# First lane turn ahead of part of the loads, triangle weights made in depthwise, halved steps at the image ends

## What was changed

In depthwise SyncE issues `turned(0)` after quads 2 to 4, ahead of the loads of quads 5 to 7 and of the second taps; quads 8 to 10 and the two small inputs of the near sum follow `turned(1)`. The loads and the arithmetic of the triangle's weights go from mix to depthwise, the arithmetic from VectorE to GpSimd, with the LSTM's biases loaded there too. The group matrix is made once, in depthwise, and kept. In the triangle the layer norm's root runs in two halves, the first two gate tiles of the next image are made before the transposes back, ScalarE makes two more input tiles ahead of the squares, and each outer product waits for its own quarter. At the LSTM's start the second tile and the residual rows are loaded after the group norm.

```diff
-def stage_depthwise(nc, x_quads, x_near, taps, kga, coef0, hf, raw, gsum):
+def stage_depthwise(nc, x_quads, x_near, taps, kga, coef0, hf, raw, gsum, group, tri, lstm_bias, biases):
...
+        for k in range(4):
+            tri_loads.append((lstm_bias[:, k:k + 1], biases[k].rearrange("a h -> h a")))
...
                 load_v(0)
                 for q in range(2, 5):
                     load_x(q)
-                load_v(1)
+                turned(0)
                 for q in range(5, STARTS[2]):
                     load_x(q)
-                sp.dma_start(ga[:, :], kga.rearrange("c i j -> c (i j)")).then_inc(near_in, 16)
-                sp.dma_start(pat[:, :, :], x_near).then_inc(near_in, 16)
+                load_v(1)
                 store_coef(0)
-                turned(0)
-                for q in range(STARTS[2], RING):
-                    load_x(q)
                 for q in range(QUADS):
                     if q < LAST:
                         turned(q + 1)
+                    if q == 0:
+                        for n_ in range(STARTS[2], RING):
+                            load_x(n_)
+                        sp.dma_start(ga[:, :], kga.rearrange("c i j -> c (i j)")).then_inc(near_in, 16)
+                        sp.dma_start(pat[:, :, :], x_near).then_inc(near_in, 16)
                     if q + RING < QUADS:
                         sp.wait_ge(xn_done, B * (q + 1))
                         load_x(q + RING)
@@ -594,6 +535,13 @@
                     if q + 2 < QUADS:
                         sp.wait_ge(val_done, GROUP * (q + 1))
                         load_v(q + 2)
+                    for dst, src in tri_loads[2 * (q - 2):2 * (q - 1)] if q >= 2 else ():
+                        sp.dma_start(dst, src).then_inc(tri_in, 16)
+                    if q == QUADS - 3:
+                        sp.wait_ge(tri_step, 3)
+                        sp.dma_start(tri.pbias[0:1, :, :], bh[:, :, :]).then_inc(tri_moved, 16)
+                        sp.dma_start(tri.pbias[1:2, :, :], bl[:, :, :]).then_inc(tri_moved, 16)
+                sp.wait_ge(tri_moved, 32)
                 sp.wait_ge(coef_stored, 16 * GROUPS)
 
             @block.gpsimd
...
+                def tri_weights(part):
+
+                    if part == 0:
+                        pool.wait_ge(tri_in, 16 * len(tri_loads))
+                        nc.gpsimd.tensor_scalar(b32[:, :, :], b32[:, :, :], SW, None, ALU.mult)
+                        nc.gpsimd.tensor_scalar(g32[:, :], g32[:, :], SW, None, ALU.mult)
+                        nc.gpsimd.tensor_scalar(p32[:, :, :], p32[:, :, :], SW, None, ALU.mult)
+                        nc.gpsimd.tensor_scalar(wz_rep[:, :], wz_rep[:, :], SW, None, ALU.mult).then_inc(tri_step, 1)
+                    elif part == 1:
+                        pool.wait_ge(tri_step, 1)
+                        nc.gpsimd.memset(tri.pbias[:, :, :], 0.0)
+                        nc.gpsimd.tensor_copy(bh[:, :, :], b32[:, :, :])
+                        nc.gpsimd.tensor_copy(tri.gh[:, :], g32[:, :])
+                        nc.gpsimd.tensor_copy(tri.ph[:, :, :], p32[:, :, :]).then_inc(tri_step, 1)
+                    elif part == 2:
+                        pool.wait_ge(tri_step, 2)
+                        nc.gpsimd.tensor_tensor(tri.gl[:, :], g32[:, :], tri.gh[:, :], ALU.subtract)
+                        nc.gpsimd.tensor_tensor(tri.pl[:, :, :], p32[:, :, :], tri.ph[:, :, :], ALU.subtract)
...
...
+                group_matrix(nc, pool, group_ready, group)
                 for q in range(QUADS):
                     norm(q)
+                    if q == 4:
+                        tri_constants()
+                    if 19 <= q < 28:
+                        tri_weights(q - 19)
 
...
 
                 def outer(b, i, tt, start):
 
-                    if start and tt == 0:
-                        pe.wait_ge(znl_done, b * 4 + 4)
-                    if not start:
+                    if start:
+                        pe.wait_ge(znl_done, b * 4 + tt + 1)
+                    else:
                         pe.wait_ge(o_done, b * TILES + (i * (2 * PT) + (tt - 3)))
                     zih, zil = (v[:, bass.ds(i * (2 * P), 2 * P)].rearrange("p (m w) -> p m w", m=2)
                                 for v in (znh, znl))
@@ -1136,6 +1140,16 @@
                         last = products(out, ((zhr, zih), (zhr, zil), (zlr, zih)))
                     last.then_inc(o_summed, 1)
 
+                def gate_product(b, i, tt, opening):
+
+                    T = b * TILES + (i * (2 * PT) + tt)
+                    pe.wait_ge(lo_done, T + 1)
+                    if not opening:
+                        pe.wait_ge(g_done, T - 1)
+                    xht, xlt = plane_tile(xh, i, tt), plane_tile(xl, i, tt)
+                    products(halves_of(gps[tt % 2][:, :]), ((gh[:, :], xht), (gh[:, :], xlt), (gl[:, :], xht))
+                             ).then_inc(g_summed, 1)
+
                 def rows(b, i, first, start):
 
 
@@ -1148,15 +1162,10 @@
                         return last
 
                     for tt in range(2 * PT):
-                        T = b * TILES + (i * (2 * PT) + tt)
                         if not first:
                             outer(b - 1, i, tt, start)
-                        pe.wait_ge(lo_done, T + 1)
-                        if not (first and start and tt < 2):
-                            pe.wait_ge(g_done, T - 1)
-                        xht, xlt = plane_tile(xh, i, tt), plane_tile(xl, i, tt)
-                        products(halves_of(gps[tt % 2][:, :]), ((gh[:, :], xht), (gh[:, :], xlt), (gl[:, :], xht))
-                                 ).then_inc(g_summed, 1)
+                        if first or not start or tt >= 2:
+                            gate_product(b, i, tt, first and start and tt < 2)
                         if tt == 1:
                             if not (first and start):
                                 pe.wait_ge(prod_done, b * NGR + i)
@@ -1166,15 +1175,15 @@
                             project_tile(tt - 1)
                     project_tile(2 * PT - 1).then_inc(p_summed, 1)
 
-                def triangle(b, first):
+                def triangle(b, first, last):
                     pe.wait_ge(ab_done, b * NGR + NGR + 1)
                     pe.wait_ge(prod_done, b * NGR + NGR)
                     pe.wait_ge(g_done, b * TILES + TILES)
                     for q in range(CI // CQ):
                         for u in range(CQ):
-                            last = nc.tensor.transpose(turn_ps[q][:, u * P:(u + 1) * P], sb[:, :, q * CQ + u],
+                            turned = nc.tensor.transpose(turn_ps[q][:, u * P:(u + 1) * P], sb[:, :, q * CQ + u],
                                                        ident[:, :])
-                        last.then_inc(b_turned, 1)
+                        turned.then_inc(b_turned, 1)
                     pe.wait_ge(al_done, b * NGR + NGR + 1)
                     if not first:
 
...
-                                        ((bh[:, c, :], ah[:, q, :, u]), (bl[:, c, :], ah[:, q, :, u]),
-                                         (bh[:, c, :], al[:, q, :, u])))
-                    last.then_inc(z_summed, 1)
+                        last_product = products(zps[:, c * H:(c + 1) * H],
+                                                ((bh[:, c, :], ah[:, q, :, u]), (bl[:, c, :], ah[:, q, :, u]),
+                                                 (bh[:, c, :], al[:, q, :, u])))
+                    last_product.then_inc(z_summed, 1)
+                    if not last:
+                        pe.wait_ge(bl_done, b * (CI // CQ) + CI // CQ)
+                        for tt in range(2):
+                            gate_product(b + 1, 0, tt, True)
                     zf = zc[:, :, :].rearrange("j i c -> j (i c)")
                     for q in range(4):
                         pe.wait_ge(zn_done, b * 4 + (q + 1))
                         for u in range(4):
                             at = (4 * q + u) * P
-                            last = nc.tensor.transpose(zps[:, at:at + P], zf[:, at:at + P], ident[:, :])
-                        last.then_inc(z_turned, 1)
...
                                          scale=DESCALE * DESCALE).then_inc(ab_done, 1)
 
                 def batch(b, first=False, last=False):
-                    hi(b, 0, 1, start=first, own=first)
+                    if first:
+                        hi(b, 0, 1, start=True, own=True)
                     sig(b, 0, 0, first)
                     with act.Fori(1, NB) as i:
                         hi(b, i, 0, own=first)
@@ -1277,6 +1292,7 @@
 
                     if not last:
                         hi(b + 1, 0, 0)
+                        hi(b + 1, 0, 1)
                     if not first:
                         act.wait_ge(o_summed, b * TILES)
                     for u in range(2):
@@ -1285,8 +1301,10 @@
                         nc.scalar.activation(zq[:, u * (ZN // 2):(u + 1) * (ZN // 2)],
```

(135 more changed lines are left out.)

68 lines of the change are left out of this document (19 added, 49 removed).

## The program it belongs to

```python
# layer 0: two circular 7x7 depthwise convolutions (gate and value), then a scan in closed form
a_t = a_spatial * sigmoid(conv(gate_A, xn)); b_t = conv(B, xn) * sigmoid(conv(gate_B, xn))
h_final = exp(log_scan(a_t, b_t, T=8)[-1]);  x = x + h_final @ W_out + b_out
# layer 1: the triangle product
a = sigmoid((x @ Wa1 + ba1) * (x @ Wa2 + ba2)); b = sigmoid((x @ Wb1 + bb1) * (x @ Wb2 + bb2))
g = sigmoid(x @ Wg + bg)
z = einsum('bikc,bkjc->bijc', a, b)
x = x + g * (layer_norm(z, ln2_g, ln2_b) @ Wz + bz)
# layer 2: an LSTM along rows, gates i, f, o, c with biases;  layer 3: a row recurrence with a 9-tap convolution
```

## Where the time went without the edit

| what | value |
|---|---|
| median time | 2696.62 us |
| the profiled execution: own time, span | 2701.29 us, 2699.6 us |
| PE, DVE, ACT, POOL busy, share of the span | 88%, 70%, 61%, 38% |
| mean granted TensorE clock | 0.96 of full speed |
| POOL L1055 (tri_xl, one tile of the triangle) | x128, mean 1191 ns |
| POOL L609 (dw_xe, one image of one quad) | x128, mean 870 ns |
| PE L633 dw_gate<-dw_xe: idle before | 25.7 us, 22.0 of them until DMA dw_xo<-dw_xe |
| DMA dw_xq<-in_x_quads_dram | x32, 1152.0 KB, median 8.7 us from issue to landing |

### One profiled run, no edit

The page is one execution under the profiler, slowest core; times in us unless marked ns, Lnnn a source line. Parts: engine busy times, 40 slices in busy tenths (PEclk is TensorE's granted clock), DMA queues, the critical chain, the costliest instruction groups (busy, mean ns, idle before and its releaser), DMA issues. The chain is left out here.

```text
span 2699.6 us, 49480 instructions
## 1 busy us (share of the span) xinstructions
PE 2382.5 (88%) x16234; PEld 1651.2 (61%) x16234; DVE 1880.1 (70%) x3582; ACT 1645.1 (61%) x3083; POOL 1024.0 (38%) x1056
## 2 busy tenths in 40 slices
PE   4999999677767767763999999999996999999999
PEld 1333333233235555542888888888885888888887
DVE  6667656566666667678577667766776777777777
ACT  2676666555567867763777777777875333333333
POOL 1222221000024857658433433334332444444444
PEclk9999999799988989988999999999998999999999
DMA  8888855799973857658333333333333232323231
GB/s 288 243 247 233 245 149 158 247 368 371 352 247 101 281 178 264 217 180 275 131 110 124 140 140 124 111 138 140 138 109 114 100 118 101 117 101 117 103 118 55
DMA packets 282795, 478.75 MB, mean 177 GB/s; under 512 B 15826, under 2 KB 149474, under 8 KB 268386
## 3 DMA queue, kind: packets, MB, share of 16 engines
q1 hardware_dynamic: 148770, 410.49, 43.5%
q10 hardware_dynamic: 133952, 67.38, 9.0%
HBM read 291.16 MB, written 167.77 MB: 170 GB/s over the span
## 5 line engine op out<-in xcount | busy, mean ns | idle before, releaser
L1600 PE MATMUL lstm_z<-lstm_hs,lstm_wr 128*128 128x256 f32 x2048 | 486.6, 381 | 4.2 <-DVE lstm_hs L1723 3.2
L1600 PEld LDWEIGHTS lstm_z<-lstm_hs,lstm_wr 128*128 128x128 f32 x2048 | 370.6, 191 | 47.9 <-DVE lstm_hs L1723 3.9
L1762 POOL TENSOR_TENSOR lstm_xl<-lstm_xn,lstm_xh 128x512 f16<-128x512 f32 x128 | 177.3, 1386 | 449.5 <-ACT lstm_xh L1654 449.5
L1644 ACT ACTIVATE lstm_z<-lstm_z,lstm_bias 128x256 f32<-128x256 f32 x768 | 320.1, 442 | 24.7 <-PE lstm_z L1600 8.0
L1690 DVE TENSOR_TENSOR lstm_prod<-lstm_z,lstm_cell_gate 128x512 f32<-128x512 f32 x256 | 177.1, 692 | 210.6 <-ACT lstm_cell_gate L1644 210.6
L1594 PE MATMUL lstm_z<-lstm_xh,lstm_wh 128*128 128x256 f16 x1024 | 280.1, 274 | 9.8 <-DVE lstm_wl L162 9.8
L1594 PE MATMUL lstm_z<-lstm_xl,lstm_wh 128*128 128x256 f16 x1024 | 280.0, 273 | 0.0
L1594 PE MATMUL lstm_z<-lstm_xh,lstm_wl 128*128 128x256 f16 x1024 | 279.9, 273 | 0.0
L633 PE MATMUL dw_gate<-dw_xe,dw_vt 128*64 128x512 f32 x512 | 242.5, 596 | 25.7 <-DMA dw_xo<-dw_xe 22.0
L633 PE MATMUL dw_gate<-dw_xo,dw_vt 128*64 128x512 f32 x512 | 242.6, 596 | 0.0
L609 POOL TENSOR_SCALAR dw_xe<-dw_xq,dw_coef 128x576 f32<-128x576 f32 x128 | 109.5, 870 | 349.5 <-PE dw_val L633 334.2
(11 more groups left out here) (287 smaller groups left out, 6592.2 us busy)
## 6 DMA issues: line engine op xcount, KB each, us to landing
dw_xq<-in_x_quads_dram SPq DMA_DIRECT2D x32, 1152.0 KB, 8.7
tri_xin<-x SPq DMA_DIRECT2D x72, 512.0 KB, 3.8
hf<-dw_bt ACTq DMA_DIRECT2D x64, 512.0 KB, 4.5
mix_hin<-hf SPq DMA_DIRECT2D x64, 512.0 KB, 5.9
mix_xin<-in_x_mix_dram SPq DMA_DIRECT2D x64, 512.0 KB, 7.0
lstm_xin<-x SPq DMA_DIRECT2D x32, 1024.0 KB, 8.6
lstm_xres<-x SPq DMA_DIRECT2D x32, 1024.0 KB, 7.0
x<-lstm_xout SPq DMA_DIRECT2D x32, 1024.0 KB, 5.0
```

The source lines that it names most:

```text
L1600: return nc.tensor.matmul(z[q][r % 2][:, g * N:(g + 1) * N], wr[:, GATE_W[g], :], hs[:, q, :], start=False, stop=True, skip_group_check=True)
L1644: return nc.scalar.activation(out, z[q][s][:, g * N:(g + 1) * N], fn, bias=bc[:, GATE_W[g]:GATE_W[g] + 1], scale=DESCALE)
L1762: nc.gpsimd.tensor_tensor(xl[:, k, b, :], xn[:, b, :], xh[:, k, b, :], ALU.subtract).then_inc(xl_done, 1)
```

## Forecast, written ahead of the run

It took TensorE to limit depthwise once running, GpSimd to pace the triangle's images and DMA to bound mix. Minus 12, 8, 2, 1 and 2, plus 1, sum to minus 24 us: 2672.6 us, range 2663 to 2684.

## Timing with the edit

New time over old: 0.9935, so faster.

The changed kernel took 2679.73 us at the median of 4 runs (2674.32 to 2681.21), against 2696.47 us of the kernel before on the same chip (2695.39 to 2697.82): 16.7 us less. The ratio is 0.9935, with a 95% interval from 0.992 to 0.9951. The profiled execution of the changed kernel took 2674.32 us, its span is 2672.6 us; it is the fastest of the four, and so a difference of the two traces (27.0 us of span) is more than the kernel gained. Mix alone is 9.5 us shorter in the second trace, and its length scatters from run to run, as the experiments show.

What follows compares the result with a forecast made beforehand.

Steps and rivals of the forecast that it cites:

- the four places: The prediction's places of action: the depthwise start, the triangle's four image ends, the LSTM's start with other group norms, and mix.
- the start of depthwise: Depthwise: the first turn leaves the queue behind later loads, nearly the whole lead stays; minus 12 us.
- mix: Mix stage, bound by DMA: 29 small loads and their VectorE work leave it; minus 2 us.
- image ends: Triangle, four image ends: first outer product gains 1.4 us, GpSimd's two passes per tile pace the image; minus 8 us.
- The lead itself: Depthwise: first turn lands near 22 and quad 0 starts near 22.8, where the first product started at 35.10 us.
- so the queue has room: Depthwise loads: a quad load lands 8.7 us after issue at the median, against some 13.7 us a quad.
- The LSTM's start: LSTM's start: the average waits for the group matrix, VectorE for the last bias; together minus 2 us.
- The other term: LSTM's start: the average's wait for the group matrix, about 0.7 us, counted within the minus 2 us.
- The other two group norms: The two group norms besides the LSTM's: minus 1 us.
- GpSimd's wait in front of quad 20: Depthwise: before quad 20's norm GpSimd waits for loads issued only when quad 18 is done; plus 1 us.
- The way to a slower time: Depthwise: small loads delay each turn from quad 2, GpSimd's wait stalls quad 20; costs 25 us, 2710 us; slower chance 0.02.

## Afterwards

### Why the prediction was right, and where its sizes were off

The forecast was 2672.6 us, a range from 2663 to 2684, and a gain of 24 us as the likeliest; 2679.73 us and a gain of 16.7 were measured. The direction was right, and three of the four places are shown to have gained: the start of depthwise, the ends of the triangle's images, and the start of the LSTM stage. For the fourth, mix, no gain is shown.

The main cause of the outcome is that two stages became shorter: depthwise, because the first lane turn no longer waits behind loads that nothing needs yet (the lane turn is the DMA that moves half the lanes of a group of 4 channels, a quad; it landed 4.6 instead of 15.8 us after its issue, and the first product came at 23.8 instead of 35.1 us), and the triangle, because the next image starts before the end of the last one is wholly done (476.8 instead of 484.4 us between the roots of its own and of the next group norm). The three parts of the change, each timed alone, took 7.1 us (order of the issues), 6.4 us (image ends) and 2.4 us (weights in depthwise, with group matrix and LSTM start) off the median; their sum, 15.9 us, is close to the 16.7 us of the whole, so nothing points to parts that help or hinder each other. By the ratios given with the times they are 3.8, 8.1 and 4.6 us (0.14, 0.30 and 0.17% of 2697), and the first has an interval that holds no change at all: which of the first two is the larger isn't settled, and that the order of the issues is worth anything rests on the traces, not on the time.

- The start of depthwise was to give 12 us, "nearly the whole lead to stay". The lead itself was forecast well: 12.3 us by its times, 11.3 measured at the first product. That it would stay was the step that failed, the mis-sized term of the sum. By the last product of the stage it was 8.0 us in the trace of the whole change and 5.4 us with the order changed alone. Over all traces the mean of that last product is 481.7 us without the new order (483.0, 480.7, 481.3) and 476.0 with it (477.6, 475.0, 475.3), so the term is 5.7 us, not 12. The trace of the kernel before had the latest start of the three without the new order (35.1 us, against 34.2 and 33.3), so part of its 8.0 us is chance.
- The reason given for its staying was that loads land 8.7 us after issue at the median and a quad takes 13.7 us, "so the queue has room". That median is one of the whole stage. In the first 60 us the same queue fills a ring of 11 quads, and there the loads of the kernel before took 17.7 us at the median; with TensorE 11 us ahead, turn 2 met the backlog that turn 0 had left (11.8 us to landing instead of 4.6 before, and 1.71 us of wait; 13.3 and 3.18 us with the order alone). With the order alone a store that came late also held ScalarE for 10.72 us and cost 1.6 us more at quad 3. With quad 11 and the near inputs taken from in front of turn 2, it landed in 4.7 us: the queue, not the transfer, was slow. The last product came no earlier for it, since that kernel's average came 0.7 us later and a fall of the clock cost 1.7 us.
- The image ends were to give 8 us, 2 for each of four. Measured: 6.7 us with this part alone (477.7 against 484.4 us), 7.6 in the whole change. Its mechanism was right: counted from the first channel sum, the first outer product came 1.66 us earlier (13.99 against 15.65, forecast 1.4), the first quarter of the normalisation began 0.9 us earlier and the last ended 0.5 us later (forecast 0.7 and 0.6), and GpSimd's first addition came 1.6 us earlier. The first gate tile's products took 0.38 us each instead of 0.63, now that they run before TensorE's idle time; how much of the gain is theirs was not tested.
- The LSTM's start was to give 2 us, and gave 1.2: 10.6 us instead of 11.8 from its first transfer to its first product, nearly all of it behind the root of its group norm, where VectorE waits for the last transfer. The other term, 0.7 us for the average's wait for the group matrix, was worth nothing: the wait is gone, but the root comes 3.18 us after the first transfer instead of 3.24, held by ScalarE's table load, which the forecast had not counted.
- The other two group norms were to give 1 us. The triangle's root comes 2.0 us after the start of its stage instead of 3.2, a gain of 1.2; the row convolution gained nothing (9.2 us from start to first product in both), since ScalarE then waited 1.92 us for its rows instead of 0.84.
- Mix was to give 2 us. Its five times in the traces scatter more than that: 270.8, 262.4 and 275.0 us with its small loads, 267.0 and 261.3 without them. The part with the weights alone took 2.4 us off the time. The LSTM's 1.2 and the triangle's group norm's 1.2 less quad 20's 0.85 make 1.5 of it, which leaves about 1 for mix, less than these times can tell; so the forecast isn't contradicted, and no larger gain is shown.
- GpSimd's wait in front of quad 20 was to cost 1 us: 1.01 us was measured. The way to a slower time (each turn delayed by the small loads) did not come about: after quad 3 every quad of the changed kernel takes 13.73 us, or 15.27 with an average, as before, but for quad 20 (from the issues of the taps).

The sum by measured sizes is 5.7 + 6.7 + 1.2 + 1.2, 14.8 us, and up to 2 for mix, against the 16.7 that the runs show; quad 20's loss stands in the 5.7 in part already.

### What to carry to other kernels

A transfer that starts a pipeline belongs in front of the loads that only fill a buffer. Then look for the next one that the same backlog will meet: a lead at the head of a stage lasts only as far as the queue of transfers has been brought forward with it. A median time to landing, taken over a stage, need not hold for its first transfers: here it was 8.7 us against 17.7. A wait that is taken away is worth its length only if nothing else ends just behind it: the LSTM's root stood behind a table load, and the 0.7 us were not gained. And where one trace stands for a kernel, compare the profiled run's own time with the median first: here the stage bound by DMA took 262 to 275 us with the same code.

### What the runs showed of the hardware that wasn't expected

- With the near inputs and the load of quad 11 moved back, the granted clock fell to 0.60 for 4 us after two idle times of only 0.78 and 0.94 us. With the order of issues changed alone, idle times of 1.39 and 0.94 us at the same place were followed by products at full speed. So the length of a gap did not by itself tell whether the clock would fall.
- The same start does not take the same time twice. In three kernels that issue the same loads and turns up to quad 0, the first product came at 35.1, 34.2 and 33.3 us, and the taps of quad 2 were issued at 53.25, 50.97 and 50.78.
